# Feed forward: silu two positions behind the first tap, and the rounding for the second product moved to ScalarE

**Profile.** How to read it: one execution, slowest core, us unless ns; L and a number is a source line. 1 busy time by engine, 2 the same in 40 slices (tenths; PEclk the granted TensorE clock), 3 DMA queues, 4 the chain that set the end, 5 groups by cost and what they waited for, 6 DMA issues and landing times.

```text
span 2776.8 us, 54710 instructions; the slowest of 8 cores (2752.4 to 2776.8 us)
## 1 busy us (share of the span) xinstructions
PE 2250.1 (81%) x17540; PEld 1282.5 (46%) x17540; DVE 1729.3 (62%) x3514; ACT 1615.2 (58%) x2215; POOL 632.3 (23%) x552
## 2 busy tenths in 40 slices
PE   4888888783688888895799999999883678787897
PEld 2434443432455555552345555555531455555553
DVE  3377777424778888884324454445333788888885
ACT  2567788803555555550259999999912655555551
POOL 2222222000122323333232222221000032332332
PEclk9999989896799999998899999999996799999999
DMA  7576775275001111002511000100046101111000
GB/s 208 152 214 203 214 216 188 69 244 180 31 9 46 47 46 39 31 31 76 163 66 32 17 17 17 47 2 2 2 164 222 39 9 47 46 46 39 32 31 31
DMA packets 103864, 230.24 MB, mean 83 GB/s; under 512 B 8226, under 2 KB 57508, under 8 KB 102564
## 3 DMA queue, kind: packets, MB, share of 16 engines
q1 hardware_dynamic: 103588, 226.75, 25.4%
HBM read 184.78 MB, written 41.94 MB: 82 GB/s over the span
## 4 chain that ended last, share of the span: by engine, by line
PE 41%; DVE 16%; DVEq 16%; issue 9%; ACT 7%; DMA 7%; SPq 1%; POOL 1%; ACTq 1%; POOLq 0%
PE f_y L1118 7%; PE s L524 7%; ACT PR L676 5%; DVEq L1340 4%; PE f_h L1102 4%; DVEq L1350 4%; DVE T L1338 4%; PE o0b L546 4%; PE m0b L484 4%; PE s L472 3%; PE o1b L546 3%; DVE HQ L1384 2%; PE m0a L484 2%; DVE U L1341 2%; ACT T L1201 2%
## 5 line engine op out<-in xcount | busy, mean ns | idle before, releaser
L676 ACT ACTIVATE PR<-s,LC 128x1024 bf16<-128x1024 f32 (+1 forms) x832 | 840.1, 1068 | 157.7 <-PE s L524 117.3
L1118 PE MATMUL f_y<-W2T,HQ 128*128 128x512 fp8e4 x2048 | 544.4, 395 | 141.0 <-DVE HQ L1384 124.2
L1102 PE MATMUL f_h<-XQT,W1T 128*128 128x258 bf16 x4096 | 585.0, 291 | 84.4 <-DVE U L1341 78.5
L1102 PEld LDWEIGHTS f_h<-XQT,W1T 128*128 128x128 fp8e4 x4096 | 418.0, 104 | 268.8 <-issue 128.8
L1267 POOL TENSOR_TENSOR HS<-HS,SB 128x1024 f32<-128x1024 f32 x128 | 331.6, 2619 | 343.6 <-ACT SB L1230 343.4
L1210 ACT ACTIVATE HS<-U 128x256 f32<-128x256 f32 x512 | 211.0, 412 | 336.6 <-DVE U L1341 332.0
L1201 ACT ACTIVATE T<-f_h,CONVB,CONVP 128x256 f32<-128x256 f32 x512 | 284.3, 555 | 164.9 <-PE f_h L1102 160.3
L524 PE MATMUL s<-QT,KT 64*128 64x512 bf16 (+3 forms) x1664 | 325.5, 386 | 47.7 <-ACT PR L676 43.7
L1118 PEld LDWEIGHTS f_y<-W2T,HQ 128*128 128x128 bf16 x2048 | 199.8, 100 | 337.6 <-issue 193.8
L1338 DVE SCALAR_TENSOR_TENSOR T<-f_h,CONVP,T 128x256 f32<-128x256 f32 x512 | 245.9, 480 | 173.4 <-ACT T L1201 134.2
L1341 DVE SCALAR_TENSOR_TENSOR U<-f_h,CONVP,T 128x256 f32<-128x256 f32 x512 | 247.7, 484 | 39.4 <-issue 1.3
(11 more groups left out here) (158 smaller groups left out, 2672.0 us busy)
## 6 DMA issues: line engine op xcount, KB each, us to landing
WU<-w SPq DMA_DIRECT2D x64, 512.0 KB, 5.8
AXIN<-w SPq DMA_DIRECT2D x44, 512.0 KB, 5.2
AXIN<-x SPq DMA_DIRECT2D x32, 512.0 KB, 5.7
AXIN<-xb SPq DMA_DIRECT2D x32, 512.0 KB, 5.8
WST<-wqkv SPq DMA_DIRECT2D x24, 512.0 KB, 7.6
xa<-AXIN SPq DMA_DIRECT2D x16, 512.0 KB, 3.5
XIN<-xa SPq DMA_DIRECT2D x16, 512.0 KB, 5.1
W1T<-w1q SPq DMA_DIRECT2D x8, 1024.0 KB, 15.6
```

What stands on the lines that cost most here:

```text
L676: s.activation(free_ap(PR, (n % PRING) * 1024 + r * 128, w), free_ap(SC[n % 2], r * 128, w), AF.Exp, scale=0.125, bias=LC[:, 28 + c % 2:29 ...
L1102: mm = t.matmul(g["f_h%d" % (n % 3)][:, 0:XW], W1T[:, d * DH + ch * 128:d * DH + (ch + 1) * 128], XQT[:, x0 + d * XW:x0 + (d + 1) * XW], s ...
L1118: mm = t.matmul(g["f_y%d" % (2 * k + half)][:], HQ[:, (m % QRING) * TCH + k * 128:(m % QRING) * TCH + (k + 1) * 128], W2T[:, ch * D + half ...
```

**Old kernel.**

- time, median of 3 runs: 2779.05 us
- the profiled execution: 2778.31 us, span of its slowest core 2776.8 us
- busy over the span: TensorE, VectorE, ScalarE, GpSimd: 81%, 62%, 58%, 23%
- mean granted TensorE clock of the cores: 0.917 to 0.924
- first product, x4096: 585.0 us busy
- second product, x2048: 544.4 us busy
- rounding for the second product (L1384), x128: 175.5 us busy

**Reference program.**

```python
def act_quant(x):
    scale = 127.0 / jnp.clip(jnp.max(jnp.abs(x), axis=-1, keepdims=True), 1e-05)
    return jnp.clip(jnp.round(x * scale), -128, 127) / scale
...
h = bit_linear(x, w1)                      # 1024 -> 4096, ternary weights, quantized x
h = depthwise_conv1d(h.transpose(0, 2, 1), conv_w, conv_b)   # 3 taps along the tokens
h = h.transpose(0, 2, 1)
h = jax.nn.silu(h)
return bit_linear(h, w2)                   # 4096 -> 1024; h is quantized per token
```

**Modification.** Silu follows the first tap by two positions instead of one (`SLAG`), and the buffer between convolution and silu has four parts instead of two (`URING`). VectorE's running maximum of a group comes two positions later. The rounding leaves VectorE: ScalarE first adds MAGIC to the group in place, waits for that, and then subtracts MAGIC into the bf16 buffer, at the same position numbers as before. `MAG` holds both constants.

```diff
+SLAG = 2
+URING = 4
...
-    for p in range(NS + HC):
+    for p in range(POS + 1):
...
-        n = p - 1
+        n = p - SLAG
         if 0 <= n < NS:
             s.wait_ge(S["conv"], n + 1)
...
             s.activation(HS[:, (n % RING) * TCH:(n % RING + 1) * TCH],
-                         g["U"][:, (n % 2) * TCH:(n % 2 + 1) * TCH],
+                         g["U"][:, (n % URING) * TCH:(n % URING + 1) * TCH],
                          AF.Silu).then_inc(S["silu"], 1)
...
+        G = (p - HC - LAG + 2) // 4
+        if p >= HC + LAG - 2 and (p - HC - LAG + 2) % 4 == 0 and G < NS // 4:
+
+            s.wait_ge(S["hm"], G + 1)
+            h0, q0 = (4 * G % RING) * TCH, (4 * G % QRING) * TCH
+            s.activation(HS[:, h0:h0 + 1024], HS[:, h0:h0 + 1024], AF.Identity,
+                         bias=g["MAG"][:, 0:1]).then_inc(S["hround"], 1)
+            if G >= 4:
+
+                done = G - 3
+                s.wait_ge(S["hqfree"], done - done // 8)
+                if done // 8:
+                    s.wait_ge(S["y"], done // 8)
+            s.wait_ge(S["hround"], G + 1)
+            s.activation(g["HQ"][:, q0:q0 + 1024], HS[:, h0:h0 + 1024], AF.Identity,
+                         bias=g["MAG"][:, 1:2]).then_inc(S["hq"], 1)
...
-            ch, b, k = p % HC, p % 2, p % 3
+            ch, b, k = p % HC, p % URING, p % 3
...
-            if p >= 2:
-                v.wait_ge(S["silu"], p - 1)
+            if p >= URING:
+                v.wait_ge(S["silu"], p - URING + 1)
...
-        if p % 4 == 1 and p > 1 and (p - 5) // 4 < NS // 4:
-            G = (p - 5) // 4
+        if p % 4 == 3 and p > 3 and (p - 7) // 4 < NS // 4:
+            G = (p - 7) // 4
...
-        G = (p - HC - LAG + 2) // 4
-        if p >= HC + LAG - 2 and (p - HC - LAG + 2) % 4 == 0 and G < NS // 4:
-            v.wait_ge(S["hm"], G + 1)
-            if G >= 4:
-
-                done = G - 3
-                v.wait_ge(S["hqfree"], done - done // 8)
-                if done // 8:
-                    v.wait_ge(S["y"], done // 8)
-            h0, q0 = (4 * G % RING) * TCH, (4 * G % QRING) * TCH
-            v.tensor_scalar(HQ[:, q0:q0 + 1024], HS[:, h0:h0 + 1024], MAGIC, MAGIC,
-                            OP.add, OP.subtract).then_inc(S["hq"], 1)
```

More of the change, by code:

```diff
@@ L661, in sign @@
         s.activation(g["WQ8"][:, q % 4 * D:(q % 4 + 1) * D], unit_buf(g, u), AF.Sign,
-                     bias=g["MAG"][:], saturate=False).then_inc(S["wsign"], 1)
+                     bias=g["MAG"][:, 1:2], saturate=False).then_inc(S["wsign"], 1)
     for n in range(P.steps + 1):
@@ L1225, in ffn_act @@
         i = p // HC - 1
-        if i >= 0 and p % HC == 10:
+        if 0 <= i < NTC and p % HC == 10:
             s.wait_ge(S["hbc"], i + 1)
@@ L1404 @@
             "xrs", "xn", "xq", "xtr", "xcol", "xpad", "h", "tap0", "conv", "silu", "habs",
-            "hamx", "hmax", "hmaxt", "hdiag", "hbc", "hrow", "hm", "hq", "hqfree", "y",
+            "hamx", "hmax", "hmaxt", "hdiag", "hbc", "hrow", "hm", "hround", "hq", "hqfree", "y",
             "yev"]
@@ L1457, in build_nc @@
         sb(stack, "SR2", 256, F32, 32); sb(stack, "PERS", 8)
-        sb(stack, "MAG", 1); sb(stack, "ACC", NUNIT + 2); sb(stack, "CONVP", 96); sb(stack, "CONVB", 32)
+        sb(stack, "MAG", 2); sb(stack, "ACC", NUNIT + 2); sb(stack, "CONVP", 96); sb(stack, "CONVB", 32)
         def ps(st, name, cols, dt=F32):
@@ L1469, in ffn_tiles @@
                 sb(st, "AM", 1024); sb(st, "AMF", TCH); sb(st, "AB", 1024)
-                sb(st, "T0", 3 * TCH); sb(st, "U", 2 * TCH); sb(st, "SB", 2 * TCH)
+                sb(st, "T0", 3 * TCH); sb(st, "U", URING * TCH); sb(st, "SB", 2 * TCH)
                 sb(st, "DG", TCH)
@@ L1551, in _ @@
                 v.memset(g["RS"][:, 9:10], 0.5)
-                v.memset(g["MAG"][:], -MAGIC)
+                v.memset(g["MAG"][:, 0:1], MAGIC)
+                v.memset(g["MAG"][:, 1:2], -MAGIC)
                 barrier(v, "vector", SB_, 1)
```

**Forecast.** The prediction took ScalarE and TensorE together to bound the feed-forward at 2.1 us per position; 0.19 us saved at some 450 positions gave about 85 to 90 us, attention unchanged, so 2690 us, range 2635 to 2745.

**After the run.** Run time went down by 2.6%.

The changed kernel takes 2707.12 us (median of four runs, 2705.43 to 2708.27) against 2779.37 us for the kernel before in the same comparison: a ratio of 0.974, with a 95% interval of 0.9724 to 0.9755. The time lies inside the forecast range, 17 us above the forecast. The profiled core's span went from 2776.8 to 2704.6 us.

A forecast was written before the change was run, and what follows sets the result against it.

The forecast's parts named there:

- rounding leaves VectorE, the wait for it goes: Feed-forward stages: moving the rounding frees VectorE, for whose rounded activations TensorE waited 58.0 us in the 500 us read.
- with the lag, most of VectorE's wait for the first tap goes: Feed-forward: with silu a further position back and four buffers, most of VectorE's 48.8 us wait for the tap should go.
- The term for ScalarE: Feed-forward: two added passes cost 2.11 us per group, 0.53 per position; 1.75 busy, nearly 2.0 with handovers and waits.
- The term for VectorE: Feed-forward: losing the rounding saves VectorE 1.306 us per group, 0.33 per position, leaving about 1.60 of 1.92.
- ScalarE and TensorE together set the pace: Feed-forward: ScalarE at nearly 2.0 us and TensorE at 1.91 together set about 2.1 us per position.
- The sum: Feed-forward: 0.19 us saved per position at some 450 positions of two stages, about 85 to 90 us.
- The strongest rival: Feed-forward: ScalarE's rounding waits and holds back every tap, about 2.35 us per position and 2800 us; slower had 0.08.

**Why the prediction was right, and where its steps failed.**

**The main cause.** The kernel became 72 us faster because TensorE no longer waits for the rounding of the second product's activations: 124.2 us of such waits in the two stages before, 15.1 after. VectorE, the engine that held the others up, had 175.5 us of rounding; on ScalarE the same work (two passes, 145.9 and 147.1 us) finds idle time, provided that ScalarE isn't waiting for VectorE. The change works only as a whole: with the rounding moved and silu left one position behind the tap (and the maximum at its old place), the kernel took 2864 us; with silu moved and the rounding left on VectorE, 2871 us, or 2839 us with the maximum one position earlier. All three are slower than the kernel before beside them (2776 us, and 2779 us for the last).

**The step "rounding leaves VectorE, the wait for it goes": right.** Between 700 and 1200 us, the stretch read, TensorE's wait for the rounding fell from 58.0 to 2.3 us.

**The step "with the lag, most of VectorE's wait for the first tap goes": wrong.** It rose from 48.8 to 66.8 us in the same stretch. What the lag did remove is ScalarE's own wait ahead of silu: 332.0 us over the program before, 49.4 after. That is the room in which the two passes stand. But during the 2.3 us of the passes ScalarE gives out no tap, and VectorE waits then instead. The running maximum, put two positions later by the change, fills that gap in part: with it one position earlier the kernel took about 2737 us, and VectorE's wait for taps over the program was 185.4 us instead of 161.6.

**The term for ScalarE: passes slightly too small, waits too large.** The forecast had ScalarE busy 1.75 us per position, and nearly 2.0 with handovers and waits, for which it gave no row. It was busy 1.69 (388.37 us over 230 positions), and ScalarE idled 23.0 and 14.0 us ahead of the two passes in the whole program, 0.07 us per position. The passes were put at the 1.057 us of the magnitude pass and took 1.140 and 1.149 us on the mean. The magnitude pass has no bias operand from memory and they have one; the passes differ in their function too, and no run separates the two. The Trainium skill, "ScalarE: Activation LUTs", section "What ACT_TABLE_LOAD costs", gives about 93 ns for each such per-partition operand; the trace agrees roughly, with 83 and 92 ns.

**The term for VectorE: too large a relief.** The forecast took 1.306 us per group from VectorE, which left 1.60 us of 1.92 per position. About half of those 1.306 us was not work: the rounding's own length is 0.685 us (its median), the rest was a wait behind GpSimd's scaling (with the scaling cut to 8 of 256 columns, the rounding of the kernel before fell from 1.378 to 0.687 us on the mean). That wait passed to another operation. The maximum, 1.30 us on the mean over the program before, took 1.70 us after: 44.3 us more over 112 of them. In the stretch from 900 to 1000 us VectorE was busy 77.97 of 100 us, which at 2.17 us per position is 1.69, not 1.60. Over the 500 us it was busy 1.88 us per position before (405.38 over 216) and 1.70 after (391.75 over 230): 0.17 us were gained, which is what the rounding's own 0.685 us makes over four positions, and not 0.33. With the same cut of the scaling in the changed kernel the maximum fell to 1.216 us and the kernel to 2637 us; the kernel before came to 2702 us. So the hold-up cost about as much after the change as before it.

**The step "ScalarE and TensorE together set the pace": not as forecast.** No engine fills the 2.17 us per position: TensorE was busy 1.86 (428.66 us over 230), VectorE 1.70, ScalarE 1.69. What is left is one engine waiting for another, and VectorE's 1.70 has its hold-up behind GpSimd in it: the cut scaling, which shortens that, took 70 us off the changed kernel.

**The sum: right in size, high by a quarter.** 2.1 us per position were forecast and 2.17 measured (500 us over 230 positions), 89 us of gain against 72. The saving per position was put at 0.19 us and measured 0.14 (2.31 to 2.17). The forecast's own figures do not quite meet: 2.31 less 2.1 is 0.21, and both products run together at 211 of the 256 positions of each stage, 422 in all and not 450; the two slips nearly cancel. That the pace came so near 2.1 is in part luck, since ScalarE was put too high and VectorE too low. The forecast counted on the lag to empty VectorE's wait and on all 1.306 us to be gone; neither held, and the waits for the convolution (78.5 to 109.7 us) and for the token scales (6.8 to 32.8 us) took back 57 us.

**The strongest rival, that ScalarE becomes the serial bottleneck: real, and kept off by the lag.** The forecast gave it 2.35 us per position and 2800 us; the 2.35 does not follow from the 2.51 us per group it names, which with the 1.22 of before make 1.85. In the changed kernel ScalarE's first pass waited 23.0 us for GpSimd's scaling in all and the second 2.1 us for free buffers. But with the lag taken away the rival came true at 2864 us: silu waited 315.5 us for the convolution, with the passes and the next tap queued behind it, and VectorE waited 326.6 us for taps.

**What to carry to other kernels.**

Before work is moved to an engine that looks half idle, ask whether its idle time lies ahead of an operation that waits for the crowded engine: moved work then queues behind that wait, and the two engines take turns. Give the producer a lead of one more step (and the buffers for it) in the same change, and judge the parts together, since here each part alone lost 2 to 3% and both together gained 2.6%. And when an operation's mean is far above its median, try its median as the price of its removal: the excess may be a collision, as here, and another operation may take it over.

**What the runs showed of the hardware.**

VectorE's hold-up behind GpSimd lasts until GpSimd's operation has ended, in the case shown. In the changed kernel, GpSimd's and VectorE's timelines:

```profile
954.48 2.37 POOL L1285 TENSOR_TENSOR HS<-HS,SB 128x1024 f32<-128x1024 f32 x1
```

```profile
954.21 0.48 DVE L1359 SCALAR_TENSOR_TENSOR U<-f_h,CONVP,T 128x256 f32<-128x256 f32 x1
954.61 3.32 DVE L1367 TENSOR_TENSOR AM<-AM,AB 128x1024 f32<-128x1024 f32 x1
```

The maximum ends at 957.93, 1.08 us after the end of the scaling at 956.85, which is about its own length. GpSimd is held in turn: its scaling, 2.362 us in the median, took up to 3.382. In the run with silu moved and the rounding left on VectorE, a scaling that follows a held maximum began at 938.77, 1.12 us before the maximum ended (936.59 + 3.30), and took 3.32 us. The convolution, with one input from PSUM, stayed at 474 to 488 ns throughout. The Trainium skill, "SBUF — State Buffer", section "Who interferes with whom", says that a VectorE operation in a two-port mode, or with two SBUF inputs against a GpSimd operation that reads SBUF, contends with GpSimd for a shared pair of ports, which the one that issues first holds for its whole instruction while the other is blocked; the trace agrees for the maximum (two inputs, 1.217 us in the median, up to 3.319), in both directions. The rounding (one input, 0.685 us in the median, up to 2.834) would have to run in a two-port mode for that, which no run here shows.

A long wait of TensorE is paid for twice here. In the run with silu moved and the rounding left on VectorE, busy time by engine before, in and after a wait of 5.8 us, and TensorE's products around it (four of the second kind, `f_y`, or eight of the first, `f_h`, in a row):

```profile
930.00:937.00 7.00, 7.00 (x48) 4.49 (x46) 5.30 (x14) 4.58 (x10) 1.25 (x3) 1.00 0.57 226
937.00:942.80 5.80, 0.01 (x2) 0.03 (x2) 5.50 (x3) 2.70 (x4) 5.80 (x3) 0.88 0.27 92
942.80:948.00 5.20, 5.20 (x17) 2.49 (x18) 2.31 (x6) 0.87 (x2) 4.35 (x2) 0.50 0.00 0
```

```profile
935.09 1.02 PE L1120 MATMUL f_y<-W2T,HQ 128*128 128x512 fp8e4 x4
935.95 1.06 PE L1104 MATMUL f_h<-XQT,W1T 128*128 128x258 bf16 x8
942.80 1.86 PE L1120 MATMUL f_y<-W2T,HQ 128*128 128x512 fp8e4 x4 [5.79 <-DVE HQ L1386]
944.46 1.93 PE L1104 MATMUL f_h<-XQT,W1T 128*128 128x258 bf16 x8
```

After the idle stretch the granted clock is 0.50, the lower of its two levels (1.2 of 2.4 GHz), for the next 5.2 us, and the same products take about 1.8 times as long: 1.86 us for four of the second kind, 1.02 before the wait, and 1.93 for eight of the first, 1.06 before. Part of the changed kernel's gain seems to be this: with shorter waits the mean granted clock of the cores went from 0.917 to 0.924 up to 0.924 to 0.932, and the second product's busy time fell from 544.4 to 531.8 us. No run separates this part.
